# First batch: q of four heads projected into replicated rows, the key mean from the sum over tokens, keys made by halves

## The chip, the cores and the metric

The kernel runs on one core of one Trainium2 chip. The metric is the time of one execution in device microseconds (us), as the median of several runs. The engines are PE (TensorE), DVE (VectorE), ACT (ScalarE), POOL (GpSimd) and SP (SyncE, which here only issues DMAs). Each takes its instructions in order from its own list; they wait for each other by semaphores that are written out by hand.

## What is computed

x is 4 batches of 1024 tokens of width 128, in float32. The output is x + attention(LN(x)) + mixture(LN(x)).

```
xn = layernorm(x)
q = (xn @ Wq.T + bq) / sqrt(8)          # 16 heads of 8
k, v = split(xn @ Wkv.T + bkv)          # one key/value head of 8
qr = q.reshape(batch, 16 * 1024, 8)     # a row is 8 columns of q
attn = softmax(qr @ k.T) @ v            # scores 16384 x 1024 per batch
out = x + attn.reshape(...) @ Wo.T + bo
        + sum of top-2 of 8 experts (capacity 1280) + 2 shared experts
```

## The kernel before

**Scores in two halves of precision.** The score matmul takes keys and q in a rounded float32 type, so each is split into a high and a low part. A score is the sum over 32 rows: for each of the 8 columns d, four products of key part and q part. So row 32g + 4d + r of `keys` holds a part of column d of the key (for every group g the same), with the low part in odd rows; the rows of `queries` hold the q of head 4a + g, with the high part at r < 2 and the low part at r >= 2. `wk` is Wk with its columns repeated in this order, so a projection gives the keys at once in 128 replicated rows. For q the matmul gives one row per column, on ACT or DVE q is split into `q_high` and `q_low`, and DMAs place each row where `queries` wants it (`place_queries`, L278): 16 DMAs a batch (four a, four r), for the first four heads of batch 0 in two halves of 512 tokens, so eight, four of them for the first half.

**The start** (DVE L792 to L815, ACT L479 to L492, PE L910 to L922, SP L297 to L307). DVE normalises batch 0 (L553), PE turns its eight tiles (L901), ACT copies them out of PSUM (L481). PE makes q of the first half (L916), both halves of k (L918, L920), q of the second half (L921) and the values and gate logits (`gates`, L907). ACT adds bias and scale to q (L486) and makes the high part (L488). DVE takes the keys out of PSUM with a running sum (`take_keys`, L557), takes the mean over the 1024 keys off (L561 to L563; a constant shift of all keys changes no softmax), makes the high part in the odd rows by a mask (L571) and subtracts it (L572), and makes q low (L575). The first scores (L940) wait for keys and for the four DMAs.

**The main loop.** A period u holds the scores of one chunk of 128 keys for four groups (L940, four matmuls of 32 rows side by side), two exponentials of 128x1024 on ACT (L500) and the weighing with v of the chunk before (L955). There are 256 periods; `scores(u + 1)` is issued ahead of `weigh(u - 1)`. Scores wait for exponential 2u - 2, weighing for 2u - 1. Six PSUM banks hold scores, one the weighed output, and one (`side`) is for everything else.

**Side tasks.** Everything else is cut into tasks that share the one `side` bank. `place_side_work` (L64) fixes at which half-period t = 2u or 2u + 1 each one is issued; PE does its matmuls there (`side_matmuls`, L959) and first waits until the task before has been read out of the bank (`side_read`); DVE reads it there (`side_work`, L704). From t = 12 on come "turn" (four tiles of another batch turned by PE, copied to `xn_t` by DVE, L709) at 12, 14, 18, 20, 24, 26 and "gate" at 16, 22, 28; then the shared experts, "keys" and "query" of the next batches (for these DVE does L557 to L572 and L730, L733, L575), "rank" at 48, the routed experts and the output.

**DVE between the tasks.** In every half-period DVE also does one step of a list, in order: for batches 1 to 3 statistics (L531) and aggregates (L536) at t = 0 to 5, the roots (L541 to L548) at t = 6, the normalisation (L553) of batch 1 at t = 7, of 2 at t = 8, of 3 at t = 9. A turn waits for the normalised tiles. After the gate of batch 3 follow the steps of the routing and of the slots.

**POOL** makes constants, then for the range check the squares of q and k of batch 0 (`square_rows`, L437: L441 waits for `q_taken`, L443 for `keys_ready`), adds the bias to `base` (L449, four times, each after its base DMAs), scatters the tokens to their slots, and squares the rows of the other batches.

**SP's order:** x of batch 0; the biases; x of batches 1 to 3; the placing of q of batch 0; weights of the shared experts; the zero fill of the slots (5 MB, L314); routed weights (L319); 64 moves of x to `base` (L330); then q of batch 1 and so on.

## Time and profile before

| | |
|---|---|
| median of 3 runs | 610.2 us (610.17 to 613.5) |
| the profiled execution, own time | 611.23 us |
| its span (first to last instruction) | 609.5 us |
| PE busy / weight loads | 557.0 us (91%) / 212.8 us (35%) |
| ACT busy | 516.2 us (85%) |
| DVE busy | 257.3 us (42%) |
| POOL busy | 154.7 us (25%) |
| mean granted PE clock | 0.978 |

Times are us from the start of the span, durations us unless marked ns. A line such as `L500 ACT ACTIVATE probs<-ps` names the line of the kernel, the engine, the operation and what it writes and reads. A busy PE is not a PE at its peak, since matmuls overlap; spans on POOL are rough.

### The profile page before, as it was taken

The numbers are of one execution on the slowest core, as the hardware profiler recorded it, in microseconds if no ns is written. First come the engines' busy times: TensorE is split into PE (matmuls) and PEld (weight loads), VectorE is DVE, ScalarE is ACT, GpSimd is POOL, SyncE is SP. The second block draws the span as 40 slices with busy tenths as digits, with TensorE's granted clock in tenths as the row PEclk, the third lists the DMA queues.
The fourth block names the chain that finished last, engine by engine and source line by source line (L and its number), as shares of the span: only waits on it lengthen the run. The fifth ranks groups of instructions, "written<-read, shape, count | busy, mean of one in ns | idle before, by whom it ended". The sixth has DMA issues, their size and how long they took to land. (4 is left out here: it accounts for less than half of the span.)

```text
span 609.5 us, 10624 instructions
## 1 busy us (share of the span) xinstructions
PE 557.0 (91%) x3988; PEld 212.8 (35%) x3988; DVE 257.3 (42%) x641; ACT 516.2 (85%) x592; POOL 154.7 (25%) x174
## 2 busy tenths in 40 slices
PE   3599897999999999989999999999999999899992
PEld 2234232443444332333333333333343334233331
DVE  4973579333332435433223333632423332244443
ACT  2487776898888998989989998899999998899980
POOL 2200232777773000200000000200000000777773
PEclk9799998999999999999999999999999999999996
DMA  5398220942113000532020212332000000222332
GB/s 143 78 258 240 65 59 19 173 66 55 52 50 101 1 27 2 141 97 74 19 75 26 71 31 60 80 98 70 18 9 19 10 18 15 57 79 79 79 78 55
DMA packets 66774, 41.85 MB, mean 69 GB/s; under 512 B 15648, under 2 KB 62496, under 8 KB 66720
## 3 DMA queue, kind: packets, MB, share of 16 engines
q1 hardware_dynamic: 61808, 32.52, 20.9%
q0 software_dynamic: 4096, 8.40, 5.2%
q8 instruction: 33, 0.54, 0.4%
q10 hardware_dynamic: 816, 0.21, 0.2%
q14 instruction: 21, 0.17, 0.1%
HBM read 15.88 MB, written 16.84 MB: 54 GB/s over the span
## 5 line engine op out<-in xcount | busy, mean ns | idle before, releaser
L500 ACT ACTIVATE probs<-ps 128x1024 f32<-128x1024 f32 x512 | 491.2, 1032 | 51.5 <-PE ps L940 44.0
L955 PE MATMUL ps<-probs,v_sb 128*32 128x512 f32 x2048 | 276.1, 611 | 3.8 <-DVE o_turned L673 3.8
L940 PE MATMUL ps<-queries,keys 32*128 32x512 f32 x1024 | 131.6, 503 | 17.9 <-DVE keys L572 4.0
L940 PEld LDWEIGHTS ps<-queries,keys 32*128 32x128 f32 x1024 | 49.7, 184 | 194.3 <-ACT probs L500 166.9
L468 POOL DMA_INDIRECT xs<-results_dram,info x64 | 61.6, 962 | 148.1 <-issue 148.1
L685 DVE SCALAR_TENSOR_TENSOR gated<-tanh_sb,ps 128x256 f32<-128x256 f32 x72 | 30.3, 421 | 151.0 <-ACT tanh_sb L509 150.1
L455 POOL DMA_INDIRECT slots_dram<-xs,slot_idx x64 | 62.8, 981 | 30.5 <-issue 19.2
L955 PEld LDWEIGHTS ps<-probs,v_sb 128*32 128x32 f32 x2048 | 40.8, 108 | 68.6 <-issue 44.5
L441 POOL TENSOR_TENSOR q_sq<-q_rows 128x1024 bf16<-128x1024 f32 x4 | 8.1, 2027 | 207.7 <-DVE q_rows L730 193.1
L761 DVE COPY down_turn<-ps 128x512 f32<-128x512 f32 x39 | 27.0, 691 | 58.1 <-PE ps L1003 52.6
L990 PE MATMUL ps<-down_turn,routed_w 128*128 128x256 f32 x160 | 45.2, 405 | 1.5 <-DVE down_turn L761 1.5
L509 ACT ACTIVATE tanh_sb<-ps 128x256 f32<-128x256 f32 x72 | 28.2, 392 | 9.3 <-PE ps L984 3.5
L990 PEld LDWEIGHTS ps<-down_turn,routed_w 128*128 128x128 f32 x160 | 27.1, 189 | 25.3 <-issue 13.0
L673 DVE STREAM_TRANSPOSE o_turned<-ps 128x512 f32<-128x512 f32 x32 | 22.9, 716 | 22.5 <-PE ps L955 22.5
L997 PE MATMUL ps<-routed_w,routed_hid 128*128 128x128 f32 x160 | 28.5, 300 | 0.0
L997 PEld LDWEIGHTS ps<-routed_w,routed_hid 128*128 128x128 f32 x160 | 20.8, 190 | 21.6 <-issue 21.6
L983 PE MATMUL ps<-xn_t,wg 128*128 128x256 f32 x64 | 23.1, 444 | 2.6 <-DVE hid L690 2.6
L697 DVE SCALAR_TENSOR_TENSOR base<-xs,info,base 128x128 f32<-128x128 f32 x64 | 19.7, 349 | 11.5 <-DMA xs<-results_dram,info 10.9
L449 POOL TENSOR_TENSOR base<-base,bo_row 128x1024 f32<-128x1024 f32 x4 | 9.5, 2369 | 57.0 <-DMA base<-x 57.0
L780 DVE COPY xs<-ps 128x256 f32<-128x256 f32 x16 | 6.8, 425 | 33.3 <-PE ps L1029 33.3
L690 DVE SCALAR_TENSOR_TENSOR hid<-gated,ps 128x256 f32<-128x256 f32 x32 | 19.5, 610 | 1.1
L984 PE MATMUL ps<-xn_t,wu 128*128 128x256 f32 x64 | 19.0, 379 | 0.0
(138 smaller groups left out, 321.5 us busy)
## 6 DMA issues: line engine op xcount, KB each, us to landing
slots_dram<-zeros SPq DMA_DIRECT2D x1, 5120.0 KB, 18.9
xs<-slots_dram SPq DMA_DIRECT2D x8, 640.0 KB, 5.0
results_dram<-down_turn SPq DMA_DIRECT2D x40, 128.0 KB, 1.8
queries<-q_high SPq DMA_DIRECT2D x30, 128.0 KB, 2.6
queries<-q_low SPq DMA_DIRECT2D x30, 128.0 KB, 2.7
base<-x SPq DMA_DIRECT2D x64, 32.0 KB, 1.9
out<-out_sb SPq DMA_DIRECT2D x32, 64.0 KB
xs<-x SPq DMA_DIRECT2D x3, 512.0 KB, 5.4
```

Source lines behind the costliest of these rows:

```text
L455: nc.gpsimd.indirect_dma_start(slots_dram, bass.IndirectOffsetOnAxis(ap=slot_idx[:, k, j:j + 1], axis=0), xs[:, j, :], None, bounds_check= ...
L468: nc.gpsimd.indirect_dma_start(gathered[:, (pair % 2) * 4 + n, :], None, results_dram, bass.IndirectOffsetOnAxis(ap=idx[:, 2 * pair + c, 2 ...
L500: nc.scalar.activation(probs[:, to:to + 2, :], ps[:, s:s + 2, :], ACT.Exp, bias=-SHIFT).then_inc(exp_done, 1)
L509: nc.scalar.activation(tanh_sb[:, k % 2, :], side[:, 0:UNIT], ACT.Tanh, scale=0.5).then_inc(tanh_done, 1)
L673: nc.vector.transpose(o_turned[:, s % 2, :], ps[:, O_BANK, :]).then_inc(o_taken, 1)
L685: step(nc.vector.scalar_tensor_tensor(out=gated[:, k % 2, :], in0=tanh_sb[:, k % 2, :], scalar=1.0, in1=side[:, 0:UNIT], op0=ALU.add, op1= ...
L761: nc.vector.tensor_copy(down_turn[:, n % 2, :], side).then_inc(side_read, 1)
L940: last = nc.tensor.matmul(ps[:, (4 * u + g) % SCORE_BANKS, :], keys[rows, b % 2, c * P:(c + 1) * P], queries[rows, pair % 8, half * BANK:( ...
L955: last = nc.tensor.matmul(ps[32 * g:32 * g + 32, O_BANK, :], v_sb[:, b * TILES + c, :], probs[:, (4 * q + g) % RING, :], start=c == 0, sto ...
L983: nc.tensor.matmul(side[:, 0:UNIT], wg[:, s, :], xn_t[:, at:at + UNIT], start=True, stop=True)
L990: last = nc.tensor.matmul(side[:, k * UNIT:(k + 1) * UNIT], routed_w[:, e % 3, k, :], down_turn[:, (n + 1) % 2, UNIT:2 * UNIT], start=True ...
L997: last = nc.tensor.matmul(side[:, t * P:(t + 1) * P], routed_hid[:, n % 2, t * P:(t + 1) * P], routed_w[:, (n // UNITS_PER) % 3, 2, :], st ...
```

## The change

For batch 0 the first four heads no longer go through DMAs. `wq_first` is Wq's first 32 columns, each repeated four times, so that a projection gives q of the first four heads straight in the 128 replicated rows; ACT adds bias and scale (`q_first`), makes the high part in the rows with r >= 2 by a scale from a mask (`q_first_high`), and DVE subtracts it into `queries`. The mean of the keys comes from a matmul of `wk` with the sum of the turned x over all tokens, which ACT's accumulator gives as it copies; so each half of the keys can be made alone, shift, mask and subtraction, and the scores of the first four chunks need the first half only. The full q of batch 0 (for heads 4 to 15, and for the range check) becomes two side tasks of the loop, at t = 3 and t = 7, and its twelve DMAs follow on SP after the zero fill. `gates(0)` moves behind the first scores. The replicated weights are made on POOL, the masks on DVE before x arrives.

```diff
+    at[3], at[7] = ("query", 0, 0), ("query", 0, 1)
     return at
...
+        k_high, q_first, q_first_high = spare[:, 0:TOKENS].bitcast(f32r), spare[:, TOKENS:2 * TOKENS], spare[:, 2 * TOKENS:3 * TOKENS].bitcast(f32r)
...
             sp.dma_start(bk_first[:, :], bk_rows[0:HEAD_DIM].rearrange("(p a) -> p a", a=1)).then_inc(bk_in, 16)
+            for r in range(4):
+                sp.dma_start(bq_first[r:P:4, 0:1], bq[0:P // 4].rearrange("(p a) -> p a", a=1)).then_inc(bq_in, 16)
             for b in range(1, BATCHES):
                 sp.dma_start(xs[:, b * TILES:(b + 1) * TILES, :], x_v[b]).then_inc(x_in, 16)
-            for r in (0, 1):
-                if r == 0:
-                    sp.wait_ge(q_high_made, 1)
-                place_queries(sp, 0, 0, r, 0).then_inc(q_first_in, 16)
-            sp.wait_ge(q_high_made, 2)
-            sp.wait_ge(q_low_made, 2)
-            for r in range(4):
-                place_queries(sp, 0, 0, r, 1).then_inc(q_second_in, 16)
-            for a in range(1, 4):
-                for r in range(4):
-                    place_queries(sp, 0, a, r).then_inc(q_in[0], 16)
...
+            move_queries(0)
             for e in range(3):
                 load_weights(e)
...
+            pool.wait_ge(weights_in, 5 * 16)
+            nc.gpsimd.tensor_copy(wk[:, :].rearrange("p (g d r) -> p g d r", g=4, r=4),
+                                  wkv[:, 0:HEAD_DIM].unsqueeze(1).unsqueeze(3).to_broadcast([P, 4, HEAD_DIM, 4])).then_inc(wk_ready, 1)
+            nc.gpsimd.tensor_copy(wq_first[:, :].rearrange("p (c r) -> p c r", r=4),
+                                  wq[:, 0:P // 4].unsqueeze(2).to_broadcast([P, P // 4, 4])).then_inc(wk_ready, 1)
...
             def square_rows(b):
                 pool.wait_ge(q_taken, 2 * b + 2)
...
-                pool.wait_ge(keys_ready, b + 1)
+                if b:
+                    pool.wait_ge(keys_ready, b)
+                else:
+                    pool.wait_ge(first_keys, 2)
...
+            def take_first_queries(h):
+                cols = slice(h * BANK, (h + 1) * BANK)
+                act.wait_ge(first_q, h + 1)
+                nc.scalar.activation(q_first[:, cols], ps[:, (4, SIDE_BANK)[h], :], ACT.Identity, bias=bq_first[:, 1:2], scale=HEAD_DIM ** -0.5).then_inc(first_q_taken, 1)
+                act.wait_ge(first_q_taken, h + 1)
+                nc.scalar.activation(q_first_high[:, cols], q_first[:, cols], ACT.Identity, scale=low_row[:, 1:2]).then_inc(first_q_high, 1)
...
-                nc.scalar.activation(xn_t[:, h * BANK:(h + 1) * BANK], ps[:, h, :], ACT.Copy).then_inc(xt_copied, 1)
+                nc.scalar.activation(xn_t[:, h * BANK:(h + 1) * BANK], ps[:, h, :], ACT.Identity, accum_out=xt_sum[:, h:h + 1]).then_inc(xt_copied, 1)
...
+            def first_keys_high(h):
+                cols = slice(h * BANK, (h + 1) * BANK)
+                dve.wait_ge(first_k, h + 1)
+                step(nc.vector.tensor_scalar(k_rows[:, cols], ps[:, 5 + h, :], key_sum[:, 3:4], None, ALU.add))
+                step(nc.vector.tensor_scalar(k_high[:, cols], k_rows[:, cols], low_row[:, 0:1], None, ALU.mult))
+                nc.vector.tensor_tensor(keys[:, 0, cols], k_rows[:, cols], k_high[:, cols].bitcast(f32), ALU.subtract).then_inc(first_keys, 1)
+
+            def first_queries_low(h):
+                cols = slice(h * BANK, (h + 1) * BANK)
+                dve.wait_ge(first_q_high, h + 1)
+                nc.vector.tensor_tensor(queries[:, 0, cols], q_first[:, cols], q_first_high[:, cols].bitcast(f32), ALU.subtract).then_inc(first_queries, 1)
...
             normalise(0, range(TILES))
+            dve.wait_ge(xt_copied, 2)
+            nc.vector.tensor_tensor(xt_sum[:, 2:3], xt_sum[:, 0:1], xt_sum[:, 1:2], ALU.add).then_inc(mean_sum, 1)
+            first_queries_low(0)
+            dve.wait_ge(mean_done, 1)
+            dve.wait_ge(bk_in, 5 * 16)
+            step(nc.vector.tensor_scalar(key_sum[:, 2:3], ps[:, 2, 0:1], 1.0 / TOKENS, bk_col[:, :], ALU.mult, ALU.add))
+            nc.vector.tensor_tensor(key_sum[:, 3:4], bk_col[:, :], key_sum[:, 2:3], ALU.subtract).then_inc(centre, 1)
+            dve.wait_ge(centre, 1)
+            first_keys_high(0)
+            first_keys_high(1)
+            first_queries_low(1)
             dve.wait_ge(weights_in, 5 * 16)
...
+            dve.wait_ge(bq_ready, 2)
             take_values(0)
...
+            nc.tensor.matmul(ps[:, 4, :], wq_first[:, :], xn_t[:, 0:BANK], start=True, stop=True).then_inc(first_q, 1)
+            nc.tensor.matmul(ps[:, 5, :], wk[:, :], xn_t[:, 0:BANK], start=True, stop=True).then_inc(first_k, 1)
+            pe.wait_ge(mean_sum, 1)
+            nc.tensor.matmul(ps[:, 2, 0:1], wk[:, :], xt_sum[:, 2:3], start=True, stop=True).then_inc(mean_done, 1)
+            nc.tensor.matmul(ps[:, 6, :], wk[:, :], xn_t[:, BANK:TOKENS], start=True, stop=True).then_inc(first_k, 1)
+            nc.tensor.matmul(ps[:, SIDE_BANK, :], wq_first[:, :], xn_t[:, BANK:TOKENS], start=True, stop=True).then_inc(first_q, 1)
...
-            pe.wait_ge(k_taken, 2)
+            pe.wait_ge(centre, 1)
             scores(0)
-            pe.wait_ge(q_taken, 2)
+            pe.wait_ge(first_q_taken, 2)
+            pe.wait_ge(wk_ready, 3)
+            gates(0)
             for u in range(PERIODS):
```

## Rows read from the trace of the kernel before

**Rows 1.** The page's costliest group of instructions: busy, mean ns | idle before, releaser.

```profile
L500 ACT ACTIVATE probs<-ps 128x1024 f32<-128x1024 f32 x512 | 491.2, 1032 | 51.5 <-PE ps L940 44.0
```

**Rows 2.** Timeline of all engines, the start: start us, us taken, engine, line, operation.

```profile
11.53 2.00 PE L916 MATMUL ps<-xn_t,wq 128*128 128x512 f32 x2
...
13.33 1.91 PE L918 MATMUL ps<-xn_t,wk 128*128 128x512 f32 x2
...
13.63 0.69 ACT L486 ACTIVATE q_rows<-ps,bq_scaled 128x512 f32<-128x512 f32 x1 [1.27 <-PE ps L916]
...
17.05 1.85 PE L907 MATMUL ps<-wvg,xn_t 128*128 128x16 f32 x16
...
22.89 0.80 PE L940 MATMUL ps<-queries,keys 32*128 32x512 f32 x4 [4.00 <-DVE keys L572]
...
23.74 5.88 ACT L500 ACTIVATE probs<-ps 128x1024 f32<-128x1024 f32 x6 [3.38 <-PE ps L940]
```

**Rows 3.** Timeline of DVE, the last steps ahead of the loop.

```profile
20.00 2.79 DVE L572 TENSOR_TENSOR keys<-k_rows,mixed 128x1024 fp32r<-128x1024 f32 x1
22.72 0.68 DVE L575 TENSOR_TENSOR q_low<-q_rows,q_high 128x512 fp32r<-128x512 f32 x1
```

**Rows 4.** Timeline of DVE, from the loop's start to the first turn's copy.

```profile
23.58 1.63 DVE L531 BATCH_NORM_STATS2 bn<-xs 128x6 f32<-128x128 f32 x8
...
27.61 0.64 DVE L536 BATCH_NORM_AGGREGATE stat<-bn 128x2 f32<-128x6 f32 x8
...
33.31 6.25 DVE L553 TENSOR_SCALAR xs<-xs,stat,root 128x128 f32<-128x128 f32 x24
39.47 0.69 DVE L709 COPY xn_t<-ps 128x512 f32<-128x512 f32 x1
```

**Rows 5.** Timeline of PE, two periods of the loop and the first two turns.

```profile
27.56 1.93 PE L955 MATMUL ps<-probs,v_sb 128*32 128x512 f32 x8
...
35.77 0.51 PE L940 MATMUL ps<-queries,keys 32*128 32x512 f32 x4 [0.33 <-ACT probs L500]
36.21 1.06 PE L955 MATMUL ps<-probs,v_sb 128*32 128x512 f32 x8
...
38.05 0.66 PE L901 MATMUL ps<-ident,xs 128*128 128x128 f32 x4
...
40.21 0.66 PE L901 MATMUL ps<-ident,xs 128*128 128x128 f32 x4
```

**Rows 6.** Timeline, a query task of batch 3 on DVE and POOL beside it.

```profile
385.38 0.75 DVE L730 TENSOR_SCALAR q_rows<-ps,bq_scaled 128x512 f32<-128x512 f32 x1 [0.56 <-PE ps L972]
386.17 0.43 DVE L733 CAST q_high<-q_rows 128x512 fp32r<-128x512 f32 x1
386.21 2.13 POOL L441 TENSOR_TENSOR q_sq<-q_rows 128x1024 bf16<-128x1024 f32 x1 [137.55 <-DVE q_rows L730]
...
386.63 2.27 DVE L575 TENSOR_TENSOR q_low<-q_rows,q_high 128x512 fp32r<-128x512 f32 x1
...
388.31 2.33 POOL L443 TENSOR_TENSOR k_sq<-k_rows 128x1024 bf16<-128x1024 f32 x1
```

**Rows 7.** Timeline, the last bias addition of POOL and a wait of PE.

```profile
89.26 2.37 POOL L449 TENSOR_TENSOR base<-base,bo_row 128x1024 f32<-128x1024 f32 x1 [4.79 <-DMA base<-x]
89.32 2.36 DVE L643 COPY route<-route 128x64 f32<-128x64 f32 x1
...
99.43 1.13 PE L972 MATMUL ps<-xn_t,wq 128*128 128x512 f32 x2 [3.08 <-DVE q_high L733]
```

**Rows 8.** The page's DMA issues: number, KB each, us to landing.

```profile
xs<-x SPq DMA_DIRECT2D x3, 512.0 KB, 5.4
```

**Rows 9.** Timeline of SP's DMA issues, the first routed weight load.

```profile
37.60 13.86 SPq L319 DMA_DIRECT2D routed_w<-we_gate_t  x1
```

**Rows 10.** Windows: us, then PE, PEld, DVE, ACT, POOL busy; PEclk, DMA.

```profile
22.00:23.00 1.00, 0.10 (x4) 0.14 (x4) 1.00 (x2) 0.00 (x0) 0.13 (x1) 0.72 0.00 0
...
32.00:33.00 1.00, 1.00 (x12) 0.45 (x12) 0.85 (x5) 0.35 (x2) 0.00 (x0) 0.66 0.72 180
```

More of the change, by code:

```diff
@@ L323, in load_tokens, with move_queries @@
                              slots_dram.rearrange("(n j p) e -> n p j e", j=SLOT_TILES, p=P)[e]).then_inc(tokens_in[e % 2], 16)
+            def move_queries(b):
+                sp.wait_ge(q_low_made, b + 1)
+                if b >= 2:
+                    sp.wait_ge(scores_done, (b - 1) * CHUNKS_A_BATCH // CHUNKS_A_GROUP)
+                for a in range(0 if b else 1, 4):
+                    for r in range(4):
+                        place_queries(sp, b, a, r).then_inc(q_in[b], 16)
+            move_queries(0)
             for e in range(3):
@@ L563, in split_keys @@
                 step(nc.vector.tensor_scalar(k_rows[:, :], k_rows[:, :], key_sum[:, 3:4], None, ALU.add))
-                if b == 0:
-                    dve.wait_ge(ident_ready, 2)
-                    step(nc.vector.tensor_scalar(row_no[:, 1:2], row_no[:, 0:1], 1, None, ALU.bitwise_and))
-                    step(nc.vector.tensor_copy(low_row[:, :], row_no[:, 1:2]))
             def high_keys(b):
-                dst = key_high[:, :] if b else mixed[:, 0:8, :].rearrange("p j e -> p (j e)").bitcast(f32r)
-                step(nc.vector.tensor_scalar(dst, k_rows[:, :], low_row[:, :], None, ALU.mult))
-                nc.vector.tensor_tensor(keys[:, b % 2, :], k_rows[:, :], dst.bitcast(f32), ALU.subtract).then_inc(keys_ready, 1)
+                step(nc.vector.tensor_scalar(key_high[:, :], k_rows[:, :], low_row[:, 0:1], None, ALU.mult))
+                nc.vector.tensor_tensor(keys[:, b % 2, :], k_rows[:, :], key_high[:, :].bitcast(f32), ALU.subtract).then_inc(keys_ready, 1)
             def low_queries(cols):
@@ L723, in side_work @@
                         high_keys(b)
-                        dve.wait_ge(keys_ready, b + 1)
+                        dve.wait_ge(keys_ready, b)
                 elif kind == "query":
                     _, b, h = task
-                    if h == 0:
+                    if h == 0 and b:
                         dve.wait_ge(q_squared, b)
@@ L913, in _ @@
                 last.then_inc(first_turned, 1)
-            pe.wait_ge(weights_in, 5 * 16)
+            pe.wait_ge(wk_ready, 2)
             pe.wait_ge(xt_copied, 1)
-            nc.tensor.matmul(ps[:, 4, :], wq[:, :], xn_t[:, 0:BANK], start=True, stop=True).then_inc(first_q, 1)
-            pe.wait_ge(wk_ready, 2)
-            nc.tensor.matmul(ps[:, 2, :], wk[:, :], xn_t[:, 0:BANK], start=True, stop=True).then_inc(first_k, 1)
-            pe.wait_ge(xt_copied, 2)
-            nc.tensor.matmul(ps[:, 3, :], wk[:, :], xn_t[:, BANK:TOKENS], start=True, stop=True).then_inc(first_k, 1)
-            nc.tensor.matmul(ps[:, 5, :], wq[:, :], xn_t[:, BANK:TOKENS], start=True, stop=True).then_inc(first_q, 1)
-            gates(0)
+            nc.tensor.matmul(ps[:, 4, :], wq_first[:, :], xn_t[:, 0:BANK], start=True, stop=True).then_inc(first_q, 1)
[4 more added lines that the diff above has]
+            nc.tensor.matmul(ps[:, SIDE_BANK, :], wq_first[:, :], xn_t[:, BANK:TOKENS], start=True, stop=True).then_inc(first_q, 1)
             def scores(u):
@@ L928, in scores @@
                 step_no, c = divmod(u, GROUPS_A_STEP)
+                if step_no == 0 and c % 4 == 0:
+                    pe.wait_ge(first_keys, c // 4 + 1)
                 pair, half = divmod(step_no, HALVES)
@@ L931, in scores @@
                 if c == 0:
-                    if a == 0 and half == 0:
-                        pe.wait_ge(keys_ready, b + 1)
+                    if a == 0 and half == 0 and b:
+                        pe.wait_ge(keys_ready, b)
                     if pair == 0:
-                        pe.wait_ge((q_first_in, q_second_in)[half], 4 * 16)
+                        pe.wait_ge(first_queries, half + 1)
                     elif half == 0 and (a == 0 or pair == 1):
```

61 lines of the change are left out of this document (23 added, 38 removed).

## The prediction

> **What bounds the kernel now.** I read first the costliest groups, then the timeline of the first 24 us, then DVE alone, then PE alone around the first side tasks. The costliest group is the exponential on ACT, 512 of 1.03 us [rows 1]; it runs from 23.74 us almost to the end of the 609.5 us span. So whatever delays the chain of scores, exponentials and weighing is paid in full, and whatever makes it start sooner is gained, if the chain then keeps going. The start is one chain [rows 2]: the q matmuls at 11.53, its eviction on ACT at 13.63, the keys on DVE, the first scores at 22.89. DVE is what the scores wait for: the last subtraction for the keys takes 2.79 us and ends at 22.79 [rows 3].
>
> The second thing to see is DVE after that. From 23.58 it does the layernorm of batches 1 to 3 without a gap: statistics, roots from 30.64, 24 normalisations from 33.31, and at 39.47 the copy of the first turned half of batch 1 [rows 4]. PE had that turn done at 38.71, and its second turn starts only at 40.21, behind DVE's copy [rows 5]. So at this place DVE already sets the pace, though over the whole span it is busy only 42%.
>
> **The change part by part.** *The start.* The evictions of the turned x get an accumulator. The trace has no ACT accumulator; the bounds are 0 and a whole further activation of that size (0.69) [rows 2]; I take 0.2, near the lower end, because it hands out one column. The new q matmul then starts at 11.75, and its eviction at 11.75 + (13.63 - 11.53) = 13.85. A second activation of the same size gives q high at 15.25, and a subtraction of 0.69 [rows 3] on DVE ends at 15.95. On PE q and k take 1.80 each (11.53 to 13.33) [rows 2], so k ends at 15.35. The one-column mean matmul has no row; it lies between 0 and one full matmul of 1.8, and I take 0.6, as its two weight loads stand uncovered. The mean is then there when DVE is free. Two ops of one column give the centre at 16.35 (an estimate: 0.2 each, between nothing and the 0.26 of one normalisation of 128 columns [rows 4]). A key half is 0.75 + 0.43 + 0.69 + gaps = 1.99 [rows 6]: first half 18.3, second 20.3, q low of the second half 21.0, values and logits 21.4. The second q matmul ends near 18.1, ACT needs two activations for it (1.4), so the first exponential starts at 19.6, against 23.74: 4.1 us sooner. The second k and q matmuls I price at the upper clock, as they ran before. (The clock view says 1.00 from the start, but the first q matmul takes 2.00 us for what takes 1.13 later [rows 2, 7], so I count that stage at the lower of the two levels, 1.2 GHz.)
>
> Edits that I cost at nothing: the masks on DVE lie before the first x arrives; the weight copies move to POOL, which is idle after 5.2 us, and are needed at 11.75; if one collides with a root step on DVE it costs up to 0.6, which I put at 0.1, so DVE enters the loop at 21.5. The x loads of batches 1 to 3 stand behind four more small DMAs of SP; they land 5.4 us after issue [rows 8], so even issued at 16 us they would be there at 21.5, when DVE wants them. The sixteen gate matmuls (1.85 us [rows 2]) come between the first two scores, from 19.0 to 20.9: ACT has its first two exponentials meanwhile, and DVE takes the values only at 21.0. The query DMAs of heads 4 to 15 now wait for a side task at half-period 7, but the 16th score group needs them only some 25 us later. What was the cover of the old start, SP's moves of q, is gone altogether.
>
> *The two query tasks.* They are put at half-periods 3 and 7, ahead of the turn at 12, and each adds a matmul of 1.13 to PE [rows 7] (0.5 to 1 us of ACT idle each, as long as PE sets the pace) and to DVE 0.75 + 0.43 + 0.69 and gaps, 1.97 [rows 6]. DVE's queue is in order. Behind them stand the rest of the statistics, the roots, the 24 normalisations and then the copy of turn 1; PE waits for the copy before the second turn. So DVE's list from the loop's start to that copy was 39.47 - 23.58 = 15.9 and becomes 19.8.
>
> *POOL beside DVE.* The squares for the range check wait for q_rows. Before, the subtraction of 2.79 [rows 3] was their victim. Now q_rows is complete only after the second query task, so POOL's two tensor ops (about 2 us each [rows 6]) fall just in front of the normalisations. What such a meeting costs is in the trace once, in batch 3 [rows 6]: POOL starts at 386.21 when q_rows is written, the subtraction that takes 0.69 elsewhere takes 2.27, and the second square waits 0.4 and then runs 1.9. A copy of 64 columns beside POOL's bias addition took 2.36, as long as the addition itself [rows 7]. So the one that comes second waits for the whole of the other. The subtraction will pay 1.58. Whether a normalisation (tensor_scalar, SBUF to SBUF) is held too, no row shows; the bounds are 0 and 1.9. I take 1.9, the row of the copy being the nearest.
> The Trainium skill (SBUF — State Buffer, Who interferes with whom) says that copy, cast and tensor_scalar on VectorE can enter a mode that takes the port pair shared with GpSimd, and that the later one fully blocks. By that rule the normalisation pays the 1.9; without it the sum below is 1.9 less.
>
> *DVE's clock of events then:* loop start 21.5; half-period 3 reached after 27.61 - 23.58 = 4.0, at 25.5 [rows 4]; the matmul is there by 25.0. Query done 27.5; statistics and roots take 33.31 - 27.61 = 5.7, to 33.2; second query: rows at 34.0, high at 34.4, subtraction to 36.7; second square to 38.6; four normalisations of 0.26 to 39.7 (turn 1 on PE), all 24 (6.25 [rows 4]) to 44.9; copy 0.69, 45.6. The second turn then starts at 45.6, against 40.21: **+5.4 us**. PE, which reaches turn 1 at about 33, sits idle from there to 39.7. The 4.1 us of the start are inside this number; they are waited away.
>
> *The clock.* After 18.9 PE was idle for 4.0 us and the granted clock fell between 22 and 23 us to 0.50 (1.2 GHz) and came back between 32 and 33 [rows 10]. An idle stretch of 6 us will bring it down too. From 45.6 on PE is the bound; the scores and weighing of a period cost 0.80 + 1.93 instead of 0.51 + 1.06 [rows 2, 5], 1.2 a period of two exponentials. Bounds are 0 and three periods (3.5); I take one, **+1.2**, since PE takes up work at 39.7 already, before the second turn.
>
> *Paid back.* At 89.26 the last bias addition meets that copy in DVE's gapless chain and costs it 2.2 us (2.36 less some 0.2, as 128 columns take 0.26 [rows 4]), and PE then idles 3.08 us for DVE before 99.43 [rows 7]. The additions follow the base DMAs, and those stood on SP behind a weight load whose issue took 13.86 us, right after the zero fill [rows 9]. In the new order the zero fill goes out ahead of the moves of q and that stand goes, while the loop runs later; so against the loop the additions come more than ten us earlier. The last then lies at the place of an earlier one, and one collision is gone. Bounds: +1 (it meets something else) and -2.2; I take **-2.2**, since the row names both.
>
> Sum: 5.4 + 1.2 - 2.2 = +4.4. The profiled execution took 611.23 (span 609.5, 1.7 around it), which would become 615.6; it stands 1.0 above the median of 610.2, so I give 614.5 for a median.
>
> **The rivals.**
> 1. *The start gain goes through* (the other side): 610.2 - 4.1 = 606. It decides at the copy of turn 1: it needs DVE through its list by about 38 us, that is 16.5 us after 21.5. The list is 15.9 without the two tasks. For it: ACT really starts 4 us sooner. Against it: DVE's list has no gap to give [rows 4], and 3.9 is added to it.
> 2. *POOL holds nothing up but DVE's list grows all the same:* second turn at 21.5 + 19.8 + 0.7 = 42.0, +1.8; PE idles 3 us instead of 6, clock +0.6; paid back 2.2: 610.4. For it: the colliding square could start elsewhere. Against it: the 2.27 of batch 3 arose under just these conditions.
> 3. *The clock stays low for three periods, and the collision at 89 only moves:* 5.4 + 3.5 = +8.9, 619.1. For it: before, the low level lasted 10 us [rows 10], with weighing and scores back to back from 27.56 on [rows 5]. Against it: of what follows the second turn, the gates are bound by their sixteen weight loads and lose little at the lower level.
>
> **How the numbers follow.** The forecast gets 0.45 (own range 612 to 617.5), rival 2 0.22, rival 3 0.23, rival 1 0.10. About 1% (6.1 us) is what a measurement here can tell from no change: faster means below 604.1, slower above 616.3. Slower: nearly all of rival 3 and a fifth of the forecast, 0.31. Faster: a quarter of rival 1 and the tail of rival 2, with the whole pay-back and more, 0.05. The rest, 0.64, is within 1%. The range runs from 607.5, which leaves out rival 1, to 620.
>
> **What would show it.** The first exponential near 19.6; DVE gapless from 21.5 to 45; a subtraction q_low of about 2.3 near 34.5 with POOL's q_sq over it; a first normalisation of about 2 us; PE idle from 33 to 39 and again before the second turn at 45 to 46; a granted clock of 0.50 there. The forecast is wrong if the second turn starts before 42, or if the normalisations do not come behind the second query task; the start is wrong if the first exponential comes after 21.

## The result, and the profile after

| | before | after |
|---|---|---|
| median of 4 runs | 610.24 us | 622.13 us (621.28 to 622.34) |
| ratio, with its 95% interval | | 1.019 (1.0169 to 1.0212) |
| the profiled execution, its span | 611.23, 609.5 | 621.28, 619.5 |
| mean granted PE clock | 0.978 | 0.968 |

The change costs 11.9 us. 614.5 was forecast, with a range up to 620.0: the direction was right, the size was not, and the range missed.

The costliest group of the page after, to be read against [rows 1]:

```profile
L513 ACT ACTIVATE probs<-ps 128x1024 f32<-128x1024 f32 x512 | 491.2, 1031 | 64.8 <-PE ps L962 58.0
```

The 512 exponentials take the same 491.2 us. ACT's idle time ahead of them grew by 13.3 (51.5 to 64.8), and 14.0 more of it is ended by the scores. So nothing became slower on ACT; the loop waits longer. Where it waits is read best from the exponentials as a ruler: when the n-th of the 512 starts, less when it starts before. The columns are n, its start before (us), and the shift after (us).

```
  n   before   shift         n   before   shift         n   before   shift
  0    23.74   -5.05        16    40.18   +3.95        64   103.64   +9.21
  2    25.75   -4.08        18    42.36   +7.71       100   145.59   +9.51
  8    32.87   -3.36        20    45.68  +10.51       200   256.87   +9.53
 14    38.30   -2.86        22    47.70  +11.16       228   288.74  +10.94
 15    39.21   -2.86        56    91.13  +11.19       511   591.26  +10.84
```

The start is won, 5.05 us. By n = 14 2.86 us of it are left. They are lost, and 11 more, between n = 15 and n = 22. After that only small steps are left: -2 near n = 60, +1.4 between 200 and 228.

Timeline of all engines of the kernel after, its start; before, see [rows 2, 3]:

```profile
11.08 0.19 ACT L501 ACTIVATION_READ_ACCUMULATOR xn_t<-ps 128x1 f32 x1
...
14.08 0.28 PE L940 MATMUL ps<-xt_sum,wk 128*128 128x1 f32 x2
...
18.14 0.51 PE L962 MATMUL ps<-queries,keys 32*128 32x512 f32 x4 [1.95 <-DVE keys L805]
18.69 1.94 ACT L513 ACTIVATE probs<-ps 128x1024 f32<-128x1024 f32 x2 [1.02 <-PE ps L962]
...
21.30 1.63 DVE L544 BATCH_NORM_STATS2 bn<-xs 128x6 f32<-128x128 f32 x8
...
25.34 1.85 PE L994 MATMUL ps<-xn_t,wq 128*128 128x512 f32 x2
...
27.31 0.75 DVE L738 TENSOR_SCALAR q_rows<-ps,bq_scaled 128x512 f32<-128x512 f32 x1 [2.03 <-PE ps L994]
```

The accumulator costs one extra instruction of 0.19, the mean matmul 0.28. Scores come at 18.14, and DVE enters the loop at 21.30. The last row is a wait that the forecast did not have: the first query task's matmul began only at 25.34 and ran at the lower clock (1.85 here, 1.13 in [rows 7]), and DVE stood 2.03 us for it.

Timeline of DVE and POOL of the kernel after, second query task to the copy of turn 1; before, see [rows 4]:

```profile
34.87 0.75 DVE L738 TENSOR_SCALAR q_rows<-ps,bq_scaled 128x512 f32<-128x512 f32 x1
...
35.71 2.12 POOL L451 TENSOR_TENSOR q_sq<-q_rows 128x1024 bf16<-128x1024 f32 x1 [26.42 <-DVE q_rows L738]
36.12 2.26 DVE L583 TENSOR_TENSOR q_low<-q_rows,q_high 128x512 fp32r<-128x512 f32 x1
...
37.80 2.34 POOL L456 TENSOR_TENSOR k_sq<-k_rows 128x1024 bf16<-128x1024 f32 x1
38.31 7.80 DVE L566 TENSOR_SCALAR xs<-xs,stat,root 128x128 f32<-128x128 f32 x24
...
46.04 0.67 DVE L717 COPY xn_t<-ps 128x512 f32<-128x512 f32 x1
```

q_sq starts when q_rows is whole, and the subtraction beside it takes 2.26 where 0.69 is its own time [rows 3]. Then k_sq starts, and the 24 normalisations take 7.80 instead of 6.25 [rows 4]. Of the 32 rows of that line, batch 0's among them, the longest took 1909 ns, the shortest 329 and the median 332. The copy that PE waits for begins at 46.04, 6.6 later than before.

Timeline of PE of the kernel after, first turn to third turn, and a query task later; before, see [rows 5, 7]:

```profile
40.36 1.15 PE L922 MATMUL ps<-ident,xs 128*128 128x128 f32 x4 [5.14 <-DVE xs L566]
...
46.77 0.66 PE L922 MATMUL ps<-ident,xs 128*128 128x128 f32 x4 [2.70 <-DVE xn_t L717]
47.35 1.94 PE L977 MATMUL ps<-probs,v_sb 128*32 128x512 f32 x8
49.22 0.80 PE L962 MATMUL ps<-queries,keys 32*128 32x512 f32 x4
49.95 3.59 PE L928 MATMUL ps<-wvg,xn_t 128*128 128x16 f32 x16
...
56.07 1.11 PE L922 MATMUL ps<-ident,xs 128*128 128x128 f32 x4
...
109.41 1.13 PE L994 MATMUL ps<-xn_t,wq 128*128 128x512 f32 x2 [2.03 <-DVE q_high L741]
```

The same stretch of PE before, second turn to third turn:

```profile
40.21 0.66 PE L901 MATMUL ps<-ident,xs 128*128 128x128 f32 x4
40.80 1.06 PE L955 MATMUL ps<-probs,v_sb 128*32 128x512 f32 x8
41.80 0.51 PE L940 MATMUL ps<-queries,keys 32*128 32x512 f32 x4
42.23 1.96 PE L907 MATMUL ps<-wvg,xn_t 128*128 128x16 f32 x16
...
45.56 0.66 PE L901 MATMUL ps<-ident,xs 128*128 128x128 f32 x4
```

Two waits of PE for DVE, 5.14 and 2.70. What comes after the second is the same work instruction by instruction, and takes 9.30 us (46.77 to 56.07) instead of 5.35 (40.21 to 45.56): each group behind the turn by 1.6 to 1.8 times, the sixteen gate matmuls too.

Windows of the kernel after (us, then PE, PEld, DVE, ACT, POOL busy; PEclk, DMA share, GB/s); before, see [rows 10]:

```profile
20.00:21.00 1.00, 1.00 (x9) 0.96 (x8) 0.55 (x1) 0.63 (x1) 0.00 (x0) 0.50 1.14 347
...
36.00:37.00 1.00, 0.00 (x0) 0.00 (x0) 0.96 (x2) 1.00 (x2) 1.00 (x1) 1.00 0.00 0
38.00:39.00 1.00, 0.00 (x0) 0.00 (x0) 1.00 (x2) 0.00 (x0) 1.00 (x1) 0.50 0.00 0
44.00:45.00 1.00, 0.07 (x4) 0.00 (x0) 1.00 (x5) 0.87 (x1) 0.00 (x0) 1.00 0.72 189
50.00:52.00 2.00, 2.00 (x14) 2.00 (x10) 0.00 (x0) 1.93 (x2) 0.00 (x0) 0.50 0.45 129
58.00:60.00 2.00, 2.00 (x20) 0.77 (x16) 0.57 (x1) 1.27 (x3) 0.20 (x1) 1.00 0.28 68
```

PE is idle from 35.2 (40.36 less 5.14) and DVE full. The granted clock falls within that wait, is back at 44, and is at 0.50 again at 50, while PE is full. In the trace's clock records the low stretches (granted clock 0.50) are 20.0 to 26.8, 37.1 to 43.9, 47.3 to 57.6 and, later, 84.9 to 88.3 and 272.6 to 276.0. Before, they are 22.4 to 32.7, 73.6 to 77.1 and 101.0 to 104.4. Each kernel has one more at its end, from 610.5 and from 599.3.

### The profile page after: what moved, and what is told of

It is laid out like the page before. It is cut to its first block and busy times, and to the rows that moved or that the text cites. A ratio compares the mean times of both kernels' runs of the same rounds, so it can differ in the third digit from the quotient of the medians.

```text
span 619.5 us, 10645 instructions
## 1 busy us (share of the span) xinstructions
PE 563.8 (91%) x3994; PEld 215.9 (35%) x3994; DVE 260.1 (42%) x645; ACT 516.5 (83%) x594; POOL 154.8 (25%) x179
## 5 line engine op out<-in xcount | busy, mean ns | idle before, releaser
L513 ACT ACTIVATE probs<-ps 128x1024 f32<-128x1024 f32 x512 | 491.2, 1031 | 64.8 <-PE ps L962 58.0
L962 PEld LDWEIGHTS ps<-queries,keys 32*128 32x128 f32 x1024 | 49.6, 184 | 192.5 <-ACT probs L513 160.1
L705 DVE SCALAR_TENSOR_TENSOR base<-xs,info,base 128x128 f32<-128x128 f32 x64 | 19.6, 348 | 9.9 <-DMA xs<-results_dram,info 9.2
L922 PE MATMUL ps<-ident,xs 128*128 128x128 f32 x32 | 7.1, 366 | 17.2 <-DVE xs L566 14.5
```

The lines of the kernel that those rows point to most:

```text
L513: nc.scalar.activation(probs[:, to:to + 2, :], ps[:, s:s + 2, :], ACT.Exp, bias=-SHIFT).then_inc(exp_done, 1)
L962: last = nc.tensor.matmul(ps[:, (4 * u + g) % SCORE_BANKS, :], keys[rows, b % 2, c * P:(c + 1) * P], queries[rows, pair % 8, half * BANK:( ...
```

## The experiments

Letters in an expectation name the theories as that expectation states them. The theory carried through: DVE's list ahead of the copy of turn 1 got longer (two query tasks, and POOL's squares falling into it), PE waits twice for it, and the granted clock, which falls in the first of these waits and again 0.5 us behind the second, makes the work that follows slow. Against it stand that only the clock counts, that only one part of the list does, or that the loss arises later and elsewhere.

The kernel before was timed again beside each group of runs; its medians lie between 609.83 and 610.57, so totals of different groups compare to about 0.7 us. Four pairs of kernels are the same up to half-period 32 (after and 11, 5 and 12, 9 and 10, 13 and 14); their shifts at n = 22 differ by 0.04 to 1.09, so a single shift is good to about 1 us.

The shifts of the exponentials, as above, for the runs that the text compares (us against the kernel before; the profiled execution of each; from left to right the kernel after and experiments 1, 2, 3, 5, 6, 9, 13, 14 and 11):

```
  n   after  squares queries norms   kept    norms_   stats  list_   list_spr. after_
             _late   _late   _late   _busy2  squares  _late  spread  _route    route
 14   -2.86   -2.65   -5.20   -2.70   -3.63   -3.09   -3.99   -3.32   -4.01    -3.70
 16   +3.95   -0.37   -0.67   +4.07   +1.91   +0.34   -4.04   -3.38   -4.05    +3.12
 22  +11.16   +8.77   +8.80   +4.06   +7.30   +0.18   +1.40   -3.03   -3.72   +10.34
 40  +11.16   +8.78   +8.81   +4.06   +7.30   +0.19   +2.75   -0.94   -1.59   +10.38
 48  +11.19   +7.91  +11.01   +2.76  +10.29   +0.25   +4.88   +0.57   -3.37    +7.91
 64   +9.21   +7.05  +11.77   +1.53   +8.31   -1.74   +3.76   -1.41   -5.35    +5.93
511  +10.84   +6.02  +11.26   +3.13  +11.91   -0.60   +3.56   -0.37   -4.24    +5.89
```

### 1. POOL's squares of batch 0 behind the second turn

```diff
+            pool.wait_ge(side_read, USE[("turn", 1, 1)] + 1)
             square_rows(0)
```

> POOL's two squares of batch 0 wait for the copy of the second turn. Theory A (PE waits for DVE's list at the two turns, POOL's collisions are 3.1 us of that list): the subtraction q_low takes 0.69 again and the 24 normalisations 6.25, the first turn starts near 38.0 instead of 40.4 and the second near 43.6 instead of 46.8; the time falls by 3 us, and by up to 6 if the clock then falls later or not at all: 616 to 619. Theory B (the collisions are beside the path, the loss is the work of the two query tasks on PE): no change, 622.

Measured: 616.95, ratio 1.0091 (1.0056 to 1.0126). Timeline of DVE and PE of this kernel:

```profile
35.83 0.69 DVE L584 TENSOR_TENSOR q_low<-q_rows,q_high 128x512 fp32r<-128x512 f32 x1
36.44 6.24 DVE L567 TENSOR_SCALAR xs<-xs,stat,root 128x128 f32<-128x128 f32 x24
43.33 1.11 PE L923 MATMUL ps<-ident,xs 128*128 128x128 f32 x4 [3.57 <-DVE xn_t L718]
```

Both collisions are gone: 2.26 became 0.69 and 7.80 became 6.24, together 3.1 us. The second turn comes 3.4 earlier than in the kernel after. The time fell by 5.2, more than that, as later low stretches differ too: the shift is 2.4 lower at n = 22 and 4.8 lower at the end. So POOL's part is shown, and it is less than half of the loss.

### 2. The two query tasks behind the turn

```diff
-    at[3], at[7] = ("query", 0, 0), ("query", 0, 1)
+    at[13], at[17] = ("query", 0, 0), ("query", 0, 1)
```

> The two query tasks are issued at half-periods 13 and 17, behind the first and the second turn of batch 1, instead of 3 and 7. Theory A (order on DVE): DVE has only its old list ahead of the first copy, from 21.3 to 37.3, so the first turn comes when PE gets there (33 to 34) and the second near 38.1, 8.7 sooner than in the changed kernel; against that some 1.5 us of PE waiting for the query tasks later: 611 to 615. Theory B (the query tasks cost by their work, wherever they stand): 620 or more.

Measured: 622.59, ratio 1.0209 (1.0174 to 1.0244). I had expected 611 to 615; that missed, and the total lies where theory B put it, so only the trace can tell the two apart. The start's gain now holds in full to n = 14 (-5.20) and the first turn runs at 32.86, but the next task stands behind the same copy:

```profile
37.89 1.13 PE L994 MATMUL ps<-xn_t,wq 128*128 128x512 f32 x2 [3.38 <-DVE xn_t L717]
```

This row is PE's timeline. DVE still does all 24 normalisations before that copy, although the turn needs eight. PE waits 3.38 us, and the granted clock is low from 39.4 to 56.4, which, with the query tasks' own work, costs what the shorter list has saved: the second turn is at 40.33, 0.1 behind the kernel before, and n = 22 at +8.80. So moving the query tasks alone does not help; experiments 3, 6 and 13 show that the order of the rest of the list does.

### 3. Normalisation of batches 2 and 3 later (half-periods 14 and 20)

```diff
                     normalise(b, range(TILES))
                     yield
+                    for _ in range((0, 6, 5, 0)[b]):
+                        yield
```

> Normalisation of batch 2 at half-period 14 and of batch 3 at 20, behind the turns of batch 1, instead of 8 and 9; all else as changed. Theory A: the first turn still starts at 40.4 and its copy follows at 41.5 instead of 46.0; the second turn starts near 44.1 (PE-bound at the lower clock) instead of 46.8, so 2.7 us less, and up to 3 more if the clock comes back sooner: 616 to 619. Theory B: no change, 622.

Measured: 614.58, ratio 1.0066 (1.0044 to 1.0089), below the 616 to 619 expected. The first turn is as late as ever (40.44, with 5.05 of idle time), but the copy of turn 1 comes at 42.01, and PE goes on:

```profile
44.12 0.82 PE L924 MATMUL ps<-ident,xs 128*128 128x128 f32 x4
46.30 1.96 PE L930 MATMUL ps<-wvg,xn_t 128*128 128x16 f32 x16
```

One wait instead of two, and the clock is low once there, 37.7 to 44.5. The shift is flat at +4.06 from n = 18 to 40, where the kernel after goes on to +11.16. This one reordering is worth 7.5 us of the 11.9.

### 4. PE kept busy in its waits, first attempt

Six extra 128x512 matmuls, whose results nothing uses, stand at the two turns of batch 1: four ahead of the first, two ahead of the second, behind PE's wait for the bank.

```diff
                     _, b, h = task
+                    if b == 1:
+                        if h:
+                            pe.wait_ge(exp_done, 16)
+                        for _ in range(2 if h else 4):
+                            nc.tensor.matmul(ps[:, 0 if h else SIDE_BANK, :], wq[:, :], xn_t[:, 0:BANK], start=True, stop=True)
                     for j in range(4):
```

> PE does six matmuls more (128x512 float32, results not used): four before the first turn of batch 1, two before the second, in time in which it idles. Theory A: both turns start where they did, within 0.5 us (40.4 and 46.8), the granted clock stays at 1.00 from 28 to 60, and the 4.6 us between the shift at the second turn and that at the third are saved: 617.5. Theory C (the lower clock is hidden behind the waits for DVE and ACT): 622 or a little more.

Measured: 623.73, ratio 1.0218 (1.0195 to 1.024). The second pair came only after the wait that it was to fill, and pushed the second turn to 50.05. It tells little.

### 5. The same, ahead of the wait

```diff
+                if task[0:2] == ("turn", 1):
+                    if task[2]:
+                        pe.wait_ge(exp_done, 16)
+                        for _ in range(2):
+                            nc.tensor.matmul(ps[:, 0, :], wq[:, :], xn_t[:, 0:BANK], start=True, stop=True)
+                    else:
+                        pe.wait_ge(side_read, use)
+                        for _ in range(4):
+                            nc.tensor.matmul(side, wq[:, :], xn_t[:, 0:BANK], start=True, stop=True)
                 pe.wait_ge(side_read, use)
```

> The six extra matmuls of PE again (128x512 float32, results not used), now ahead of the wait for the copy and not behind it: four before the first turn, two into a free score bank while PE waits for the second. Theory A: both turns start where they did in the changed kernel (40.4 and 46.8, within 0.6 us), the granted clock stays at 1.00 from 30 to 60, and the shift against the kernel before stays near +6.6 behind the second turn instead of growing to +11.2: 617.5. Theory C (the lower clock is hidden behind waits): +11, 622.

Measured: 621.87, ratio 1.0184 (1.0154 to 1.0215). Timeline of PE, then the windows of this kernel:

```profile
39.60 1.01 PE L922 MATMUL ps<-ident,xs 128*128 128x128 f32 x4 [0.52 <-DVE xs L566]
...
46.01 1.01 PE L922 MATMUL ps<-ident,xs 128*128 128x128 f32 x4 [2.06 <-DVE xn_t L717]
...
49.55 1.96 PE L928 MATMUL ps<-wvg,xn_t 128*128 128x16 f32 x16
```

```profile
30.00:45.00 15.00, 12.05 (x58) 3.90 (x56) 14.45 (x51) 8.24 (x9) 4.42 (x2) 1.00 0.39 103
45.00:60.00 15.00, 13.99 (x104) 7.06 (x104) 4.91 (x13) 7.75 (x8) 0.00 (x0) 0.89 0.37 101
60.00:95.00 35.00, 30.01 (x210) 12.60 (x210) 18.10 (x39) 24.66 (x30) 9.45 (x4) 0.90 0.16 46
```

DVE's list is untouched and both turns still wait for it, yet from n = 22 to 40 the shift is +7.30 instead of +11.16. The granted clock is 1.00 through 30 to 45 and the gates take 1.96. Not all of these 3.9 us are the clock at the turns: the second turn comes 0.8 earlier here (46.01), and the clock falls once more, from 46.2 to 49.6. From the second turn (+5.80) to n = 22 the shift grows by 1.5, in the kernel after by 4.6 (6.56 to 11.16); experiment 12 has the case without a low stretch.

The total did not move: by n = 48 the shift is +10.29. Of the 3.0 us lost after n = 40, 2.0 are a longer wait of PE for `hid` (shared experts), 4.60 instead of 2.62, and it is one more collision on DVE. Timelines of POOL and of DVE of this kernel:

```profile
76.82 2.34 POOL L462 TENSOR_TENSOR base<-base,bo_row 128x1024 f32<-128x1024 f32 x1 [6.66 <-DMA base<-x]
77.03 2.41 DVE L624 TENSOR_TENSOR route<-route,route_col 128x256 f32<-128x256 f32 x1
```

This step of the routing takes 0.42 in the kernel after, where the addition starts at 76.41 and DVE comes to it only at 80.89. A low stretch at 80.3 to 87.1 stands there too, and another at 544.5 took more. Experiments 11 and 12 follow that up.

### 6 to 8. Both reorderings together, and two controls

6 is 3 with POOL's squares behind the gate of batch 2; 7 adds the query tasks at 13 and 17; 8 is the kernel before with the edit of 3 alone.

```diff
+            pool.wait_ge(side_read, USE[("gate", 2)] + 1)
             square_rows(0)
```

> Normalisations of batches 2 and 3 late and the two squares behind the gate of batch 2; the query tasks stay at 3 and 7. Theory A: first turn near 38.0, its copy at 39.1, second turn near 39.7 against 40.2 in the kernel before, so the shift behind it is -0.5 if the clock stays up in 3 us of PE idling and +2.5 if it falls; with 1.3 to 2.6 paid back between 80 and 105: 607 to 611. Theory B (the query tasks' work is the loss): 613 or more.

> As the one before, and the query tasks at half-periods 13 and 17. Theory A: nothing stands ahead of the first turn but the statistics, the roots and one batch's normalisation; first turn near 33, no wait of more than 1 us, the clock stays up, the start's 5 us are kept up to exponential 14 and the two query tasks take back 2 to 4 of them; with the pay-back 603 to 608. Theory B: the query tasks give back all, 609 to 612.

> The kernel before, with the normalisations of batches 2 and 3 behind the turns of batch 1 and nothing else changed. Theory A: its second turn waited only 0.4 to 0.8 for the copy, so 609.4 to 610. Theory E (the late normalisations are a gain of their own, whatever the start): 606 or less.

Measured: 6: 609.72, ratio 0.9983 (0.9968 to 0.9997). 7: 612.9, 1.0034 (1.0016 to 1.0052). 8: 609.63, 0.9982 (0.9968 to 0.9995). With DVE's order mended the whole loss is gone: in 6 the second turn is at 40.41 (before 40.21), the shift +0.18 at n = 22. But it beats the kernel before by no more than that edit does there. 7 missed its 603 to 608: the start's gain lasts to n = 14 (-4.45), but on DVE each query task now falls among the turns, PE waits 0.86 and 1.08 for them, and -0.40 is left at n = 22. By n = 48 it is +2.70. There POOL's addition meets a step of the routing again (2.60 instead of 0.42 on DVE), PE waits 4.80 for `hid`, and the clock is low from 72.6 to 79.4.

### 9. Batch 1 alone ahead of its turns

```diff
                 for b in range(1, BATCHES):
                     step(variance(b, range(TILES)))
                     yield
                     aggregate(b)
                     yield
-                inverse_root(1, BATCHES)
-                yield
-                for b in range(1, BATCHES):
+                    inverse_root(b, b + 1)
+                    yield
                     normalise(b, range(TILES))
                     yield
+                    if b == 1:
+                        for _ in range(10):
+                            yield
```

and the query tasks at 5 and 9, the squares as in 6.

> The changed kernel with DVE's list in another order: statistics, roots and normalisation of batch 1 alone at half-periods 0 to 3, those of batches 2 and 3 from 14 to 21; the query tasks at 5 and 9; the squares behind the gate of batch 2. Theory A (the loss is the order on DVE and the clock that falls in the wait): DVE has everything for the first turn by 28.4, so both turns of batch 1 start without a wait (33 and 35), the shift is -3 at exponential 14 and still -1 to -3 at 22; behind it the granted clock decides up to 3 us: 604 to 611. Theory B (the query tasks' work eats the start's gain wherever DVE's list stands): shift 0 at exponential 22, 609 to 612.

Measured: 615.08, ratio 1.0083 (1.0061 to 1.0106). Expected was a gain; it missed. Both turns of batch 1 come unwaited (34.00 and 36.02) and the shift is -4.20 at n = 20. Then the statistics of batches 2 and 3 stand in front of the third turn:

```profile
45.30 1.15 PE L925 MATMUL ps<-ident,xs 128*128 128x128 f32 x4 [3.87 <-DVE xs L567]
```

The wait only moved to the next batch, with a low clock at 43.0 to 49.8: +1.40 at n = 22. By n = 48 it is +4.88; here too one of POOL's additions meets a step of the routing (2.03 on DVE), and PE waits 4.22 for `hid`.

### 10 to 12. The routing's exponential three periods sooner

All of the kernels so far show a wait of PE for DVE's `hid` that ends at 71 to 84 us. DVE there stands for one ACT instruction, the routing's exponential, which ACT issues at period 19. Timeline of DVE of the kernel after:

```profile
80.05 0.42 DVE L621 TENSOR_REDUCE route_col<-route 128x32 f32<-128x256 f32 x1 [3.35 <-ACT route L531]
```

10 is 9, 11 the kernel after, 12 experiment 5, each with

```diff
-                if u == 19:
+                if u == 16:
```

> As stats_late, and ACT's one exponential of the routing at period 16 instead of 19, so that DVE does not wait for it and PE not for DVE (2.6 us of PE idling in the kernel before, ahead of a fall of the clock at 73.6). If that idling is what brings the clock down there: no low stretch between 65 and 95, and 3 to 6 us less than stats_late. If the wait is hidden: the same as stats_late.

> The changed kernel with ACT's routing exponential at period 16 instead of 19, nothing else. By the idling in the middle alone 2.6 us less, by the low stretch at 84.9 another 1 to 1.5: 618. The shift behind the second and third turn stays (+6.6 and +11.2).

> The changed kernel with PE's six extra matmuls ahead of the two turns (results not used) and with the routing exponential at period 16. Theory A: the 3.9 us that the upper clock saved by exponential 36 now reach the end, as no low stretch follows at 80: 614, four less than after_route. Theory F (the saving is lost later for another reason): the same as after_route.

Measured: 10: 609.46, ratio 0.9985 (0.9968 to 1.0003). 11: 617.33, 1.0114 (1.0087 to 1.0141). 12: 615.27 (611.17 to 620.02), 1.01 (1.007 to 1.013). In all three no low stretch is left between 65 and 95, and it pays: 9 to 10 is 5.6 us, after to 11 is 4.8. I had expected 12 to be some 4 below 11, the clock's share from 5; it is 2.1 in the medians, with intervals that overlap, so the totals do not tell the two apart. In the profiled execution it is 4.1 to 4.5 below from n = 22 to 200; then low stretches at 264.3 and 537.3, which 11 has not, take most of it back.

At the turns this pair shows the clock's share by itself. Timeline of PE, second turn and gates, of 11 and then of 12:

```profile
45.95 0.66 PE L922 MATMUL ps<-ident,xs 128*128 128x128 f32 x4 [2.70 <-DVE xn_t L717]
...
49.13 3.59 PE L928 MATMUL ps<-wvg,xn_t 128*128 128x16 f32 x16
```

```profile
46.44 0.66 PE L922 MATMUL ps<-ident,xs 128*128 128x128 f32 x4 [2.05 <-DVE xn_t L717]
...
48.45 1.96 PE L928 MATMUL ps<-wvg,xn_t 128*128 128x16 f32 x16
```

The clock is 1.00 in 12 from 28.8 to 264.3. Against the kernel before, in us:

| | second turn | at n = 22 | grows by | low stretch at the turns |
|---|---|---|---|---|
| after | +6.56 | +11.16 | 4.60 | 37.1 to 43.9, 47.3 to 57.6 |
| 11 | +5.74 | +10.34 | 4.60 | 36.2 to 43.1, 46.5 to 56.7 |
| 5 | +5.80 | +7.30 | 1.50 | 46.2 to 49.6 |
| 12 | +6.23 | +6.21 | -0.02 | none |
| 3 | +3.91 | +4.06 | 0.15 | 37.7 to 44.5 |
| 6 | +0.20 | +0.18 | -0.02 | 36.6 to 40.0 |

So the whole growth behind the second turn, 4.6 us, is the clock; what of it reaches the end depends on later stretches.

### 13 to 15. The list spread over the turns

13 is 9 with batch 2's statistics at t = 6 and 7, its roots at 12 and normalisation at 14, and all of batch 3 at 18 to 21. 14 adds the edit `u == 16`; 15 is the kernel before with that edit alone.

```diff
                 for b in range(1, BATCHES):
+                    for _ in range((0, 0, 2, 3)[b]):
+                        yield
                     step(variance(b, range(TILES)))
...
+                    for _ in range((0, 0, 4, 0)[b]):
+                        yield
+                    inverse_root(b, b + 1)
+                    yield
+                    for _ in range((0, 0, 1, 0)[b]):
+                        yield
                     normalise(b, range(TILES))
                     yield
```

> As stats_late (batch 1 first, query tasks at 5 and 9, squares late), but the statistics of batch 2 at half-periods 6 and 7, its roots at 12, its normalisation at 14, all of batch 3 from 18 to 21. Theory A: the third turn starts near 41.5 instead of 45.3, the shift is -3 to -4 at exponential 22 and -2 to -3 at 40; the middle of the kernel then adds between -1.5 and +2.5: 605 to 610. Theory B (the query tasks' work eats the gain): shift 0 or more at 40.

> As list_spread, with the routing exponential at period 16: 4 to 5 us less than list_spread if the middle behaves as in stats_late_route (which was 5.6 below stats_late): 601 to 606. If the saving in the middle is only luck of the clock: within 1.5 of list_spread.

> The kernel before with the routing exponential at period 16. If the wait in the middle is on its path too: 2.6 us and up to 1.4 of the low stretch less, 606 to 608. If it matters only behind the changed start: 610.

Measured: 13: 610.64, ratio 1.0013 (0.9987 to 1.0038). 14: **607.97**, 0.9959 (0.9944 to 0.9975). 15: 609.19, 0.9982 (0.9964 to 1.0001). Timelines of PE, the first of 13, the second of 14:

```profile
71.26 1.22 PE L1011 MATMUL ps<-xn_t,wg 128*128 128x256 f32 x2 [2.62 <-DVE hid L699]
```

```profile
33.99 0.66 PE L928 MATMUL ps<-ident,xs 128*128 128x128 f32 x4
36.01 0.66 PE L928 MATMUL ps<-ident,xs 128*128 128x128 f32 x4
...
41.84 0.66 PE L928 MATMUL ps<-ident,xs 128*128 128x128 f32 x4
...
68.97 0.70 PE L1011 MATMUL ps<-xn_t,wg 128*128 128x256 f32 x2 [0.90 <-DVE hid L699]
```

In 14 no turn of batch 1 or 2 waits for DVE, the wait for `hid` is 0.90, and the granted clock is 1.00 through 30 to 95. The shift is -3.72 at n = 22. Then the first turn of batch 3 waits for DVE:

```profile
51.29 0.66 PE L928 MATMUL ps<-ident,xs 128*128 128x128 f32 x4 [1.41 <-DVE route L593]
```

At n = 40 the shift is -1.59. It comes back to -3.37 at n = 48, but that is the edit of the routing: in 15, without the changed start, the same stretch gains 1.75 (-0.33 to -2.08). So of the start's 5 us some 1.6 are seen to outlive the turns; at the end the profiled execution stands at -4.24. In 13 the 2.62 us wait was followed by a low stretch at 71.1 to 77.9, and the shift went from -0.94 to +0.57.

13 and 14 came out above what was expected (605 to 610, 601 to 606). 14 beats both kernels, the kernel before by 2.2 in the median; but against 15 it gains 1.2, and the intervals of the two overlap. 15 lost its 2.08 again by n = 64: POOL's last addition meets a step of the keys on DVE (2.75 instead of 0.75), PE's wait before the query task is 4.01 instead of 3.08, and a low stretch stands at 96.7 to 103.6.

## Why the prediction failed in size

**Start: right.** First exponential at 18.69 (19.6 predicted, so 0.9 better), DVE in the loop at 21.30 (21.5), accumulator 0.19 (0.2 taken); the mean matmul took 0.28 (0.6 taken).

**Collisions with POOL: right, 0.3 less.** The subtraction took 2.26 (2.27 predicted); one normalisation took 1.91 in all, so it was held 1.58, where 1.9 was taken. Experiment 1 removes both by moving POOL alone. The Trainium skill (SBUF — State Buffer, Who interferes with whom) has a two-input operation on SBUF contend with GpSimd's reads, and counts tensor_scalar among those that can take the shared port pair; the trace agrees in both, with 2.26 and 1.91.

**Second turn: right in mechanism, 1.2 short.** 46.77 against 40.21 is +6.56, 5.4 predicted. The forecast had the first query matmul done when DVE asks for it at 25.5. The granted clock was already low from 20.0; the matmul began at 25.34, behind a weighing that took 1.94 instead of 1.06, and took 1.85, so DVE waited 2.03 until 27.31. One reading of the trace before was too strong as well: that DVE "already sets the pace" at this place. PE was at work between its two turns there and waited 0.08 us for the copy.

**The clock: the step that failed.** The term was +1.2 (one period at the lower level), the upper bound 3.5. From the second turn to n = 22 the shift grew by a further 4.6 (6.56 to 11.16). Of this 1.63 are the gates, 3.59 instead of 1.96; rival 3 was held back by the argument that the gates "lose little at the lower level", and that is wrong by this row. Nor did taking up work at 39.7 save the second turn's successors: the clock did come back at 43.9, fell again at 47.3, just behind the wait before that turn, and stayed low to 57.6. Experiment 12 measures the term by itself: with the same two waits on DVE's side, PE kept at work in them and the clock at 1.00, nothing is added behind the second turn (+6.23, then +6.21), where 11 adds 4.60. Experiment 3 leaves the second wait out, and the shift stays at +4.06.

**Paid back: nearly right.** -1.65 between n = 56 and 72 (-2.2 predicted). The last copy of 64 columns takes 0.20 instead of 2.36, and PE's wait before the query task 2.03 instead of 3.08 [rows 7]; the wait shrank by 1.05, half of the copy's 2.16, as DVE, sooner through, now stands 0.99 at 101.96 for PE's key matmul. In experiments 1 and 3, which like the kernel before have a low stretch in that place, the gain is 1.2 to 1.3; the rest I put down to that stretch, which the kernel after has not. That is argued, not shown.

**Not in the sum: +1.4 between n = 200 and 228**, where a low stretch stands at 272.6 us that the kernel before has not, behind a PE wait of 1.59; before, the like wait of 1.54 had no fall behind it.

The measured sum: 6.6 + 4.6 - 1.65 + 1.4, with -0.1 in small steps and -0.9 behind the last exponential, is +10.0, the difference of the two spans. The medians differ by 11.9, as the profiled execution of before lies 1.0 above its median and that of after 0.9 below. Rival 3 (619.1) was nearest: it had a long low stretch behind the turns, 3.5 us of the 4.6. That the collision only moves was wrong for this change, but it is what happened in experiments 2, 5, 7, 9 and 15, where the additions met other steps of DVE. Rival 1's point of decision, DVE through its list by about 38 us, is borne out in part: experiments 13 and 14 get the copies of batch 1 there, and at n = 22 -3.0 and -3.7 us are left of the start's gain; the next waits take over half of it.

What stays open: why one wait of PE is followed by no low stretch and another, as long, by a short or a long one, and how much each place where an addition of POOL can meet DVE is worth.

## What to carry to other kernels

Before moving work earlier, list what stands in the in-order queue between the new place and the next thing another engine waits for; here putting off 16 normalisations that no turn yet needed gave back 7.5 us, putting off the two added tasks nothing. Price a PE wait as its length and then, if the clock falls, the work behind it at the lower clock, every matmul of it, small ones too. When work moves in time, look again at what POOL does beside DVE, also far behind the edit. And a gain at the start counts only if every later hand-over has room for it: follow it with a ruler, such as the start of each exponential, and see where it stops.

## What the runs showed of the hardware that was not expected

- Sixteen 128x16 matmuls with their weight loads take 1.96 us at the upper level of the granted clock and 3.59 at the lower.
- The granted clock fell at 20.0 us in the kernel after, with PE at work from 18.14 on and idle for 1.95 us before that.
- The later low stretches are not tied to a stage. The same `hid` wait (2.61 to 2.63 us) was followed by none in experiments 1 and 3, by one of 3.4 us in the kernel after and in 6, and by one of 6.8 us in 4 and 13. From n = 40 to 48 the shift against the kernel before moves by -0.87 and -1.30, by +0.03 and +0.06, and by +1.48 and +1.51. So a low stretch there goes with some 1 us if it is short and some 2.5 us if it is long, an estimate from these differences and as much as most of the edits here are worth.
- A `TENSOR_TENSOR` of 128x256 on DVE took 2.41 us beside POOL's addition in experiment 5 and 0.42 without it.
- An ACT activation with an accumulator is followed by a read of 0.19 us.
